# An eight-layer transformer kernel: gated sums split between VectorE and GpSimd, attention and tree seams reordered, and a new order of the expert layer

## The chip, the cores and the metric

The kernel runs on the 8 cores of one Trainium2 chip. Each core has its own part of the batch and never talks to another. The time is device microseconds of one execution, that of the slowest core. A core has five engines that run side by side and meet at semaphores: TensorE (PE; its weight loads are PEld), VectorE (DVE), ScalarE (ACT), GpSimd (POOL) and SyncE (SP), which here only starts the transfers.

## What is computed

A stream `x` of 32 sequences, 128 tokens, 128 features goes through eight layers, each `x = x + layer(layernorm(x))`; `ctx` is 77 tokens a sequence.

```python
x = x + L0_xattn(ln(x), ctx)   # 16 heads of 8
x = x + L0_ffn(ln(x))          # 8 decision trees of depth 7: silu(logits) on the path taken
x = x + L1_xattn(ln(x), ctx)   # 16 heads, scores clipped to +-100, keys masked
x = x + L1_ffn(ln(x))          # 16 experts of 64, best 2 of 4 groups, best 4 experts, and a shared one
x = x + L2_xattn(ln(x), ctx)   # slots: 3 rounds of attention and a GRU cell
x = x + L2_ffn(ln(x))          # 8 experts, the best 2 by a gate
x = x + L3_xattn(ln(x), ctx)   # one head, masked
x = x + L3_ffn(ln(x))          # token mix, squared relu, sigmoid gate
```

The layer that the largest edit touches:

```python
logits = einsum('bsd,ed->bse', x, gate_w) + gate_b
keep = one_hot(top_k(logits, 2)[1], 8).sum(-2)
gate = softmax(where(keep > 0, logits, -inf))
expert_out = einsum('bsd,edo->bseo', x, expert_w) + expert_b
out = einsum('bseo,bse->bso', expert_out, gate)
```

## The kernel before

A core holds four sequences (`SEQS`) in two pairs (`PAIRS`, g = 0 and 1); `cols(g)` are the 256 columns of a pair. Everything is fp32 but for masks and the expert weights' three bf16 parts. `x` stays in SBUF, tokens on partitions. All weights are loaded at the start, so transfers play no part after 50 us.

Each layer is a `Phase` with a function for each engine. An engine runs its part of all phases one behind the other, in the order written by hand; there is no planner. Only semaphores (`wait_ge`) tie the engines together, and an engine that waits holds all that is behind it. PSUM's eight banks are given out by hand too.

Between two layers stands the same seam, for each pair (L233 to L303): `add` on VectorE adds the layer's result to `x`, then takes means and variances (`statistics`), GpSimd raises the variance to -1/2 (`power`), VectorE makes `xn` (`normalise`), TensorE turns it (`turn`), ScalarE copies it to `xnT` (`take_turned`). Where TensorE would idle, `keep_clock` (L225) has it multiply a tile of zeros into a free bank: `BETWEEN` = 26 of them at a seam.

**Attention** (`HeadsAttention`, runs 0 and 1; run 1 has `follows` and clips). A unit i of 8 is half the heads of a sequence. TensorE makes `scores`, VectorE the largest and the differences (`softmax`, L654), ScalarE the `exps`, TensorE turns the powers (`turn_powers`), ScalarE copies them (`take_powers`), TensorE sums the values (`sum_values`). In run 0 VectorE subtracts the largest (L674), in run 1 GpSimd does (`subtract`, L681), unit 0 still within the tree's part. After the sums of a sequence ScalarE copies them (`take_sums`), VectorE divides them (`divide`, L889), TensorE turns the heads (`turn_heads`) and projects them (`project_out`), VectorE adds. In run 0 ScalarE loads the table of Silu (`load_table`, L223) when the last exps are issued, at i = 5.

**Tree** (`TreeFFN`): 16 steps of two chunks: `logits`, VectorE's `decisions`, `count` of right turns, ScalarE's `silu`, VectorE's `mask`, `product`. Parts of both neighbours are woven in: `self.before` finishes the attention ahead, `self.after` begins the one behind (`project_q`, `scores` of units 0 and 1).

**Expert layer** (`MoeFFN`): per pair 9 `up` products of 256 columns, taken by ScalarE with Relu (`rectify`) and squared in place (`square`); meanwhile VectorE routes (27 steps: `score_groups`, `rank_groups`, `find_experts`, `share_out`), its result is turned (`turn_parts`), spread over the rows of the units by a product (`spread_weights`, banks 2 and 3), multiplied in by VectorE (`weigh`), and `product` sums up. The ups use banks 0 and 1 in turn:

```python
if m >= 2:
    pe.wait_ge(self.relu_ready, m - 1)
nc.tensor.matmul(bank[:, self.UP + m % 2, cols(0)], ...
```

**Slots** (`SlotAttention`) begin with 26 idle matmuls, the turn of pair 1 and 10 more; untouched.

**Gated layer** (`GatedFFN`): TensorE turns both pairs, makes the gate's logits of all sequences (`route`, L2054), then for each sequence j two products of 512 columns (`products`, L2064): the 8 experts' outputs in two banks, three sequences at a time. VectorE ranks the logits by comparing all pairs (`count_larger`, 5 instructions of up to 256 columns) and makes `gate`. For each j VectorE multiplies experts 0 to 3 by their gates in one instruction (L2151), ScalarE experts 4 to 7 in four (L2113), GpSimd adds both halves (L2163, 512 columns), and TensorE sums the four left over by a product with the identity (L2079) and adds the biases (L2083). The fourth sequence's products wait for the first one's bank. VectorE then adds pair by pair into `x` (L301).

**Last attention** (`ContextAttention`): 26 idle matmuls, the turns of both pairs, scores.

## Time and profile before

| | us |
|---|---|
| three runs | 230.82, 233.57, 233.76; median 233.57 |
| profiled execution, its own time | 233.57 |
| its span, slowest core (7) | 231.8 |
| spans of all cores | 224.6 to 231.8 |
| core 7: TensorE busy | 214.1 (92%) |
| VectorE, ScalarE, GpSimd busy | 148.2, 109.6, 47.6 |

The span is from the first to the last instruction of a core; the rest of an execution's own time (1.8 us) lies around it. TensorE's busy time holds 36.1 us of idle matmuls, so a busy TensorE is not one that works. PEclk is the clock granted to TensorE as a share of 2.4 GHz. In the timeline a row is: start, duration, engine, line, operation, out<-in with shapes, count, and in brackets how long the engine idled before it and who ended that.

### The profile page before, as it was taken

How to read it: one execution, taken by the hardware profiler on the slowest of the kernel's cores; microseconds unless marked ns; L12 is line 12 of the kernel's file. 1: busy time of each engine (PE TensorE's matmuls, PEld its weight loads, DVE VectorE, ACT ScalarE, POOL GpSimd, SP SyncE). 2: the span in 40 equal slices, each digit the busy share in tenths (PEclk: the TensorE clock that was granted, in tenths of full speed). 3: DMA queues.
4: the chain of work that ended last, by engine and by line, in shares of the span. 5: the costliest groups of instructions: out<-in, count | busy, mean ns of one | idle time of the engine just before them, and what ended most of it. 6: DMA issues, size and time to landing. Idle time of an engine off the chain costs nothing.

```text
span 231.8 us, 3757 instructions; the slowest of 8 cores (224.6 to 231.8 us)
## 1 busy us (share of the span) xinstructions
PE 214.1 (92%) x1277; PEld 168.9 (73%) x1277; DVE 148.2 (64%) x502; ACT 109.6 (47%) x290; POOL 47.6 (21%) x77
## 2 busy tenths in 40 slices
PE   8869997999999969997989988999999989999994
PEld 5548887978878757887756846978787764788872
DVE  5497586177688688956476664356677667255662
ACT  2557758334445567556454631556665513403122
POOL 5291401010010255343010011203021121720110
PEclk9999999589999999999999999999999999888888
DMA  6999300000000000000000000000000000000001
GB/s 123 274 324 334 106 3 3 0 0 0 3 0 1 0 0 4 0 4 0 0 1 3 0 0 0 3 0 0 1 4 0 0 3 0 0 0 4 0 0 45
DMA packets 3067, 7.21 MB, mean 31 GB/s; under 512 B 283, under 2 KB 2075, under 8 KB 2664
## 3 DMA queue, kind: packets, MB, share of 16 engines
q1 hardware_dynamic: 3048, 6.97, 10.0%
q8 instruction: 10, 0.16, 0.3%
q14 instruction: 9, 0.07, 0.1%
HBM read 6.71 MB, written 0.26 MB: 30 GB/s over the span
## 4 chain that ended last, share of the span: by engine, by line
PE 70%; DVE 15%; ACT 7%; issue 5%; POOL 2%; POOLq 0%; DVEq 0%; ACTq 0%
PE bank L229 8%; PE bank L775 8%; PE bank L643 6%; PE bank L998 6%; PE bank L1017 5%; PE bank L761 4%; PE bank L1375 4%; PE bank L2064 3%; PE bank L1346 3%; ACT slots_powers L1837 2%; PE bank L2079 2%; PE bank L275 2%; PE bank L1705 1%; DVE xn L266 1%; PE bank L1008 1%
## 5 line engine op out<-in xcount | busy, mean ns | idle before, releaser
L229 PE MATMUL bank<-idle 128*128 128x256 bf16 x255 | 36.1, 301 | 1.0 <-POOL rms_eps L373 1.0
L229 PEld LDWEIGHTS bank<-idle 128*128 128x128 bf16 x255 | 27.2, 108 | 7.4 <-POOL rms_eps L373 1.0
L258 POOL TENSOR_TENSOR ln_rstd<-ln_shifted_var,minus_half 128x2 f32<-128x2 f32 x16 | 11.2, 702 | 97.7 <-DVE ln_shifted_var L252 97.7
L775 PEld LDWEIGHTS bank<-x_v,head_powersT 128*128 128x128 f32 x192 | 25.4, 200 | 0.6
L775 PE MATMUL bank<-x_v,head_powersT 128*128 128x36 f32 x192 | 25.7, 276 | 0.0
L843 ACT COPY head_powersT<-bank 128x384 f32<-128x384 f32 x32 | 15.2, 481 | 14.0 <-PE bank L761 13.9
L1068 ACT ACTIVATE wide<-bank,w_tree_in 128x256 f32<-128x256 f32 (+1 forms) x32 | 13.5, 471 | 15.9 <-DVE tree_decide L1102 15.9
L761 PE MATMUL bank<-w_first,head_powers 128*128 128x128 f32 x96 | 16.0, 279 | 5.2 <-ACT head_powersT L843 2.6
L643 PE MATMUL bank<-x_own_kT,head_qT 128*128 128x308 f32 x64 | 19.5, 426 | 0.7 <-ACT head_qT L713 0.5
L998 PE MATMUL bank<-xnT,w_tree_in 128*128 128x256 f32 (+1 forms) x64 | 18.9, 416 | 0.3 <-ACT wide L1068 0.3
L761 PEld LDWEIGHTS bank<-w_first,head_powers 128*128 128x128 f32 x96 | 11.9, 151 | 8.4 <-issue 3.6
L1017 PE MATMUL bank<-wide,w_tree_out 128*128 128x256 f32 (+1 forms) x64 | 16.5, 379 | 0.0
L1113 DVE SCALAR_TENSOR_TENSOR wide<-bank,w_tree_in,wide 128x256 f32<-128x256 f32 (+1 forms) x32 | 14.0, 479 | 1.6 <-ACT wide L1068 0.5
L998 PEld LDWEIGHTS bank<-xnT,w_tree_in 128*128 128x128 f32 (+1 forms) x64 | 12.5, 207 | 2.7 <-ACT wide L1068 1.1
L643 PEld LDWEIGHTS bank<-x_own_kT,head_qT 128*128 128x128 f32 x64 | 11.0, 190 | 3.7 <-issue 0.8
L266 DVE TENSOR_SCALAR xn<-x_stream,ln_mean_var,ln_rstd 128x128 f32<-128x128 f32 x32 | 11.3, 393 | 3.5 <-POOL ln_rstd L258 3.5
L681 POOL TENSOR_TENSOR head_below<-head_below,head_largest 128x616 f32<-128x616 f32 x8 | 9.8, 1220 | 14.9 <-DVE head_largest L670 14.9
L835 ACT ACTIVATE head_powers<-head_below 128x616 f32<-128x616 f32 x16 | 11.6, 727 | 2.1 <-POOL head_below L681 1.9
L301 DVE TENSOR_TENSOR x_stream<-bank,x_stream 128x256 f32<-128x256 f32 x14 | 5.9, 422 | 10.4 <-PE bank L2083 4.7
L1102 DVE TENSOR_SCALAR tree_decide<-bank,w_tree_in 128x256 bf16<-128x256 f32 x16 | 7.7, 483 | 7.0 <-PE bank L998 6.9
L1017 PEld LDWEIGHTS bank<-wide,w_tree_out 128*128 128x128 f32 (+1 forms) x64 | 10.9, 190 | 1.0
L1375 PE MATMUL bank<-wide,w_moe 128*128 128x256 f32 x36 | 9.8, 395 | 1.1 <-ACT wide L1444 0.8
(250 smaller groups left out, 412.1 us busy)
## 6 DMA issues: line engine op xcount, KB each, us to landing
w_moe<-in_moe SPq DMA_DIRECT2D x1, 1184.0 KB, 16.6
w_tree_in<-in_tree_in SPq DMA_DIRECT2D x1, 1029.0 KB, 9.7
w_tree_out<-in_tree_out SPq DMA_DIRECT2D x1, 1024.0 KB, 12.7
w_gated<-in_gated SPq DMA_DIRECT2D x1, 584.0 KB, 17.4
w_slots<-in_slots SPq DMA_DIRECT2D x1, 580.0 KB, 13.9
w_masks<-in_masks SPq DMA_DIRECT2D x1, 335.8 KB, 10.1
w_x<-in_x SPq DMA_DIRECT2D x1, 323.5 KB, 6.6
x_stream<-in_x SPq DMA_DIRECT2D x2, 128.0 KB, 4.3
```

The costliest lines, as they stand in the source:

```text
L229: self.nc.tensor.matmul(self.bank[:, bank, cols(0)], self.idle[:, :], self.idle[:, 0:1].broadcast_to([128, PAIR * TOK]), start=True, stop= ...
L266: last = self.nc.vector.tensor_scalar(self.xn[:, j, :], self.x[:, j, :], self.mean_var[:, j, 0:1], self.rstd[:, j:j + 1], ALU.subtract, AL ...
L643: last = chip.nc.tensor.matmul(chip.bank[:, self.SCORES + quad, 0:QUAD * KEYS], buf.qT[:, quad, seq(j)], self.context.own_kT[:, j, :, :] . ...
L761: last = nc.tensor.transpose(bank[:, self.TURNED + g, c * TOK:(c + 1) * TOK], padded[:, at:at + 128], chip.ident[:, :])
L775: last = nc.tensor.matmul(bank[:, self.SUMS, self.WIDTH * part:self.WIDTH * (part + 1)], buf.powersT[:, part, c * TOK:(c + 1) * TOK], self ...
L835: nc.scalar.activation(buf.powers[:, i % 2, :, 0:KEYS], buf.below[:, i % 2, :, :], ACT.Exp, scale=self.SCALE).then_inc(self.buf.powers_rea ...
L843: nc.scalar.copy(buf.powersT[:, q % QUADS, :], bank[:, self.TURNED + g, 0:self.CHUNKS * TOK])\
L998: nc.tensor.matmul(bank[0:m, self.IN + k % self.IN_BANKS, cols(0)], w_in[:, at:at + m], chip.xnT[:, cols(g)], start=True, stop=True)\
L1017: nc.tensor.matmul(bank[:, self.OUT[g], cols(0)], w_out[0:m, t, c, :], self.masked[0:m, k % self.BUFFERS, cols(g)], start=(k % self.PER == ...
L1068: nc.scalar.activation(self.act_of[0:m, k % self.BUFFERS, cols(g)], bank[0:m, self.IN + k % self.IN_BANKS, cols(0)], ACT.Silu, bias=b_in[0 ...
L1113: nc.vector.scalar_tensor_tensor(out=self.masked[0:m, k % self.BUFFERS, cols(g)], in0=bank[0:m, self.COUNT + c, cols(0)], scalar=target[0: ...
L1375: nc.tensor.matmul(bank[:, self.OUT[g], cols(0)], w["w_down"][:, k, :], self.units[:, k, cols(g)], start=(n == 0), stop=(n == self.C - 1))\
```

## The change

- Run 1's units 0 and 7: VectorE subtracts the largest itself, in `softmax`; GpSimd does units 1 to 6.
- End of run 1: `sum_values(6, 0)` ahead of `turn_powers(7, 0)` on TensorE; the exps of unit 7 between the two `take_powers` of unit 6 on ScalarE.
- End of run 0: the table load moves from i = 5 to i = 7, behind the copy of `xnT`. End of the tree: the table load of Exp goes ahead of the squares and the last copy.
- Tree: `scores(0)` of run 1 goes ahead of product 14, behind the last count.
- Expert layer: pair 0's ups use four banks (two of them the spreads'), 12 of 15 idle matmuls go, `turn(1)` ahead of the first product, parts of pair 1 turned ahead of `product(1, 0)`, ups of pair 1 in another order, `square(0, 1)` ahead of the routing's exps on ScalarE, `divide` inside `score_groups` on VectorE, `take_out(1)` ahead of the slots' copy.
- Gated layer: the best two come from the top-8 and its index instructions; VectorE multiplies experts 0 to 3 one by one and adds each to `x` at once; ScalarE scales experts 4 to 7 as before; GpSimd sums these for sequences 0 to 2 down to one tile; VectorE adds that to `x` for pair 0 in one instruction, TensorE adds it up for sequences 2 (one tile) and 3 (four tiles) on top of the biases. Statistics of pair 0 stand between VectorE's last four pieces. A product of the first sequence stands between the two halves of the gate's logits.
- Last attention: 18 idle matmuls instead of 26.

The diff, cut:

```diff
 softmax, clipped:
+            if i in (0, self.UNITS - 1):
+                dve.wait_ge(buf.largest_ready, self.unit(i) + 1)
+                dve.wait_ge(buf.below_ready, self.unit(i))
+                nc.vector.tensor_tensor(out=below, in0=below, in1=bc(largest, 3, KEYS),
+                                        op=ALU.subtract).then_inc(buf.below_ready, 1)
 attention, scalar:
+            elif i == self.UNITS - 2 and self.follows:
+                exps(self.UNITS - 1)
             take_powers(i, 1)
             if i == 7:
                 chip.take_turned(act, self.p + 1, 0, BESIDE)
+                if self.next_table:
+                    chip.load_table(self.next_table)
...
-            if i == self.UNITS - 3:
+            if i == self.UNITS - 3 and not self.follows:
                 exps(self.UNITS - 1)
-                if self.next_table:
-                    chip.load_table(self.next_table)
 tree, tensor:
             count(step)
+            if step == self.CHUNKS // 2 - 1:
+                pe.wait_ge(self.act_ready, self.CHUNKS)
+                self.after.scores(pe, 0)
             if step:
                 product(step - 1)
...
-        pe.wait_ge(self.act_ready, self.CHUNKS)
-        self.after.scores(pe, 0)
         product(self.CHUNKS // 2 - 1)
 expert layer, tensor:
+        chip.keep_clock(pe, 3, self.PARTS)
+        chip.turn(pe, self.p, 1, BESIDE)
         product(0, 0)
-        chip.keep_clock(pe, 4, self.SPREAD)
-        chip.turn(pe, self.p, 1, BESIDE)
-        chip.keep_clock(pe, 4, self.SPREAD)
         self.route(pe, 1)
         up(1, 0)
         up(1, 1)
-        chip.keep_clock(pe, 3, self.SPREAD)
         turn_parts(0)
...
 gated layer, tensor:
+        chip.turn(pe, self.p, 0, TURN[0])
         w.wait(pe)
-        route()
-        for j in range(self.Y_BANKS):
-            products(j)
+        route(0)
+        chip.turn(pe, self.p, 1, TURN[1])
+        products(0)
+        route(1)
+        for at in range(1, 4):
+            products(at)
         turn_gates()
-        products(self.Y_BANKS)
+        products(4)
+        products(5)
         for j in range(SEQS):
-            add_up(j)
+            biases(j)
+        for at in (6, 7, 8):
+            products(at)
+        add_up(2, self.HALF, self.HALF + 1)
+        add_up(3, self.HALF, GATED)
 gated layer, vector:
+        def take(j, e):
+            dve.wait_ge(self.y_ready, self.y_made(j, e))
+            if e:
+                dve.wait_ge(self.by_vector, self.vector_done(j, e - 1))
+            nc.vector.scalar_tensor_tensor(
+                out=chip.x[:, j, :], in0=self.place(j, e), scalar=self.gate[:, j, e:e + 1],
+                in1=chip.x[:, j, :], op0=ALU.mult, op1=ALU.add).then_inc(self.by_vector, 1)
 last attention:
-        chip.keep_clock(pe, chip.BETWEEN, 4)
+        chip.keep_clock(pe, 18, 4)
```

The 16 pieces of `take` run in this order: (0, 0), (1, 0), (0, 1), (1, 1) and so on to (1, 3), then (2, 0) to (2, 3); the merge and the add of pair 0; then (3, 0) to (3, 3) with the statistics of pair 0 between them; then the add of pair 1. The product of 512 columns is one of `PIECES`; the last two are of 256.

## Rows read from the trace of the kernel before

**Rows 1.** List of cores: span, mean granted TensorE clock.

```profile
core 0: 228.2 us, clock 0.985
core 1: 224.6 us, clock 1.000
...
core 7: 231.8 us, clock 0.958
```

**Rows 2.** Windows of core 7: busy us of PE, PEld, DVE, ACT, POOL, then PEclk.

```profile
41.00:43.00 2.00, 2.00 (x12) 2.00 (x10) 0.00 (x0) 0.37 (x1) 0.00 (x0) 0.50 0.00 0
200.00:220.00 20.00, 19.61 (x135) 16.25 (x134) 10.03 (x59) 3.07 (x14) 3.46 (x5) 0.81 0.00 1
```

**Rows 3.** Windows of core 0.

```profile
200.00:220.00 20.00, 18.79 (x150) 15.60 (x150) 12.11 (x68) 3.42 (x14) 4.32 (x7) 1.00 0.00 1
```

**Rows 4.** Timeline of core 7, end of run 0 and the tree.

```profile
36.72 1.28 ACT L223 ACT_TABLE_LOAD   x1
...
38.12 0.26 ACT L851 COPY head_raw<-bank 128x144 f32<-128x144 f32 x1
...
38.90 0.52 PE L761 MATMUL bank<-w_first,head_powers 128*128 128x128 f32 x3 [1.36 <-ACT head_powersT L843]
...
52.79 0.59 DVE L266 TENSOR_SCALAR xn<-x_stream,ln_mean_var,ln_rstd 128x128 f32<-128x128 f32 x2
```

**Rows 5.** Timeline of core 1, the same places.

```profile
37.78 0.52 PE L761 MATMUL bank<-w_first,head_powers 128*128 128x128 f32 x3 [1.36 <-ACT head_powersT L843]
...
48.97 0.59 DVE L266 TENSOR_SCALAR xn<-x_stream,ln_mean_var,ln_rstd 128x128 f32<-128x128 f32 x2
```

**Rows 6.** Timeline of core 7, end of the tree.

```profile
77.76 0.99 DVE L723 TENSOR_SCALAR head_qT<-bank,w_x 32x256 f32<-32x256 f32 x2
...
82.44 0.42 DVE L301 TENSOR_TENSOR x_stream<-bank,x_stream 128x256 f32<-128x256 f32 x1 [0.43 <-PE bank L294]
```

**Rows 7.** The chain that ended last, there: start, us, what.

```profile
79.01 1.27 PE bank L643 x4
...
81.15 1.04 PE bank L643 x4
```

**Rows 8.** Groups by line and form, core 7: busy us, mean ns, idle before.

```profile
L681 POOL TENSOR_TENSOR head_below<-head_below,head_largest 128x616 f32<-128x616 f32 x8 | 9.8, 1220 | 14.9 <-DVE head_largest L670 14.9
...
L674 DVE TENSOR_TENSOR head_below<-bank,head_largest 128x616 f32<-128x616 f32 x8 | 6.4, 799 | 0.3
...
L892 DVE TENSOR_TENSOR head_out<-head_raw,head_inverse 128x128 f32<-128x128 f32 x8 | 2.5, 309 | 0.3
```

**Rows 9.** Timeline of core 7, end of run 1 and the expert layer.

```profile
106.28 0.42 DVE L301 TENSOR_TENSOR x_stream<-bank,x_stream 128x256 f32<-128x256 f32 x1
...
111.83 0.59 PE L1241 MATMUL bank<-w_moe,xnT 128*128 128x16 f32 x4
...
116.75 0.42 DVE L301 TENSOR_TENSOR x_stream<-bank,x_stream 128x256 f32<-128x256 f32 x1 [0.82 <-PE bank L704]
...
125.06 1.28 DVE L1500 TENSOR_TENSOR wide<-wide,bank 128x512 f32<-128x512 f32 x2 [0.70 <-ACT wide L1449]
...
131.57 0.19 DVE L1336 TENSOR_TENSOR moe_parts<-moe_rest,moe_parts 128x32 bf16<-128x32 f32 x1
...
134.15 0.61 PE L1364 MATMUL bank<-moe_partsT,w_masks 48*128 48x256 bf16 x4 [0.46 <-ACT moe_partsT L1454]
...
141.16 0.44 PE L294 MATMUL bank<-w_first,outT 128*128 128x128 f32 x2 [0.74 <-ACT outT L288]
```

**Rows 10.** Timeline of core 0, the gated layer and the next seam.

```profile
191.44 0.19 DVE L2130 TENSOR_TENSOR gated_logit<-bank,w_gated 128x32 f32<-128x32 f32 x1 [1.67 <-PE bank L2054]
...
194.68 0.19 DVE L2145 TENSOR_TENSOR gated_gate<-gated_kept,gated_total 128x32 f32<-128x32 f32 x1
...
204.58 0.42 DVE L301 TENSOR_TENSOR x_stream<-bank,x_stream 128x256 f32<-128x256 f32 x1 [1.56 <-PE bank L2083]
...
206.86 0.60 DVE L266 TENSOR_SCALAR xn<-x_stream,ln_mean_var,ln_rstd 128x128 f32<-128x128 f32 x2 [0.33 <-POOL ln_rstd L258]
```

265 lines of the change are left out of this document (161 added, 104 removed).

## The prediction

> **What bounds the kernel now.** I read the list of cores first. The eight cores do the same work and still end 7 us apart: core 1 at a mean granted clock of 1.000 needs 224.6 us, core 0 at 0.985 needs 228.2, core 7 at 0.958 needs 231.8 [rows 1]. The time is that of the slowest core, so the windows of core 7 come next. They show two slow stretches: 0.50 (the 1.2 GHz level) around 41 to 43 us, 0.81 from 200 us to the end [rows 2]. Core 0 has the first and not the second: in 200 to 220 us its clock is 1.00 [rows 3]. So the 0.81 stretch costs 231.8 - 228.2 = 3.6 us. The first is priced by setting core 7 beside core 1, which never falls: the same product after TensorE's pause stands at 38.90 and 37.78 (1.12 apart, a later start), the same normalisation in the tree at 52.79 and 48.97 (3.82 apart) [rows 4, 5]. The fall costs 3.82 - 1.12 = 2.7 us. It comes some 2 us after a pause of 1.36 us in TensorE, of which both cores have one; only core 7 falls, so the pause is on an edge.
>
> Third, the timeline. TensorE is busy 92% of the span, but at each seam between two layers it waits for a chain VectorE, GpSimd, VectorE (variance, power, normalise) or for ScalarE, and idle matmuls fill part of it. The change works on five such seams, so I go through them in order. Core 7's timeline serves until 142 us, core 0's for the gated layer, since there it is free of the 0.81.
>
> **1. End of the first attention.** ScalarE loads the Silu table at 36.72 for 1.28 us, and its next work starts at 38.12 [rows 4]: 1.40 us during which the copies that TensorE waits for stand still. That is the pause of 1.36. After the change the load follows the copy of xnT of the tree. The copies move up by 1.4. The load then sits before the last copy of sums (ScalarE would be idle there otherwise): copy of xnT ends at about 40.2, load and its carrier take 1.4 to 1.5, so the sums are taken at 41.7 where an undisturbed clock gave 42.5. Net -0.8 (bounds: 0 if the load moves whole onto the path, -1.4 if it is hidden whole). Behind it wait the division, the first decision and the first silu. With the pause gone, TensorE is nearly continuous until 41 us, and I take the fall of the clock as gone: -2.7 (bounds 0 and -2.7; there is no third outcome). ScalarE's table is priced otherwise by the Trainium skill, page "ScalarE: Activation LUTs", section "What ACT_TABLE_LOAD costs": 1283 ns for the load and about 1380 ns of drain. Its first figure agrees with the row; by the whole 2.66 us the sums would be taken at 42.9 and the -0.8 would be +0.4. The measured gap of 1.40 decides against it; it is a rival below.
>
> **2. End of the tree.** Scores of unit 0 move ahead of product 14. They need the q rows that VectorE writes at 77.76 to 78.75 [rows 6]; in the chain of before they start at 79.01 [rows 7]. So they can start at 78.8, 0.2 earlier, and product 14 now waits behind them. Unit 0's subtraction goes from GpSimd (1.22) to VectorE (0.80) [rows 8]. Both help unit 0 by 0.6. But the turn back of the second pair is behind scores 0, two products and scores 1 in TensorE's order: a scores step takes 1.04, a pair of products of 256 columns 81.15 - 79.01 - 1.27 = 0.87 [rows 7], so 78.83 + 1.04 + 0.87 + 0.87 + 1.04 = 82.65. The turn takes 0.4, and VectorE's add comes at 83.07 where it was 82.44 [rows 6]. The softmax of unit 1 stands behind that add and its statistics, and TensorE waits for unit 1 before it goes on with scores 3. So unit 1 decides, and this seam loses 0.6 (bounds -0.6, if unit 0 decides, and +1.0, with VectorE's subtraction late too).
>
> **3. End of the second attention.** GpSimd no longer subtracts unit 7; VectorE does, ahead of the add of pair 0, which stood at 106.28 [rows 9] and moves to 107.1. The exps of unit 7 come behind a copy, so ScalarE takes the sums and makes TensorE's first copy without waiting for unit 7, and TensorE's pause there shortens. VectorE's chain now decides: from an add to the end of its second normalisation 206.86 + 0.60 - 204.58 = 2.9 pass where no power is late [rows 10], so 110.0. Turn 0.44, copy 0.4 and a semaphore behind it: the routing product at 111.05 instead of 111.83 [rows 9]. -0.8 (bounds -1.2 and +0.8: the whole subtraction on the path with nothing given back).
>
> **4. Expert layer.** Before, VectorE's division of the last heads stands behind the group scores, and its add of pair 1 waits 0.82 us more for the projection [rows 9]. After, the division is three steps in; the turned heads come at 113.5, the projection ends at 115.0, and VectorE reaches the add at 115.15 without a wait, 1.6 earlier than 116.75. xnT of pair 1 gains more, as ups on four banks and the squares are out of ScalarE's way: routing of pair 1 is answered at 120.2, and the first weighing starts at 122.1, not 125.06. From there to the last part of pair 1 (131.57 + 0.19) lie 6.7 us of VectorE work that doesn't change, so the parts are ready at 128.85. Before, TensorE then still had a product and ups in hand and spread the weights only at 134.15, 2.4 after the parts [rows 9]. After, I add its work from 122.2 on (six ups and eight products at 0.43, half of the 0.87 above; two spreads at 0.35) to 128.9, and with turn, copy and spread it is at 129.8: 134.15 - 129.8 = 4.35, of which 0.8 was point 3. So -3.55. Twelve of the fifteen idle matmuls go with it; they filled waits that the earlier parts close, and one pause of about 0.9 us stays, ahead of the turn of pair 1. Last, the copy of the second output goes ahead of the copy of the slots: the turn back at 141.16, which waits 0.74 for it [rows 9], gains 0.65. Together -4.2 (bounds -5 and -1; the latter if ScalarE sets the pace of the second half and only the add's wait of 0.8 and part of the last swap stay).
>
> **5. Gated layer, core 0's clock.** TensorE now does a turn and a product ahead of the second routing product: 512 columns cost what two products of 256 did, 0.87, and the turn 0.44; less the 0.4 of waiting that they fill, the logits come 0.9 later, at 192.4. The chain to the gates was 191.44 to 194.87 [rows 10]. The new one has 10 waited steps at about 0.22 (0.19 and a semaphore, as the last) and 8 instructions that don't wait, at 0.1: 3.0. No row shows it in this form; bounds 2.4 and 3.6. Gates at 195.4, 0.5 later than before. Then VectorE multiplies and adds 16 pieces of 128x128 into x. No row has this form; the nearest is the head division's 0.31 [rows 8]. I take 0.29 where pieces alternate and 0.33 where each waits for the last: eight and four give 3.6, so 199.1; merge and add of pair 0 with their waits to 200.1; four pieces (1.2) with pair 0's statistics between them (1.1) to 202.4. The add of pair 1 to the end of its normalisation is the 2.9 of point 3, so 205.3 against 207.46 [rows 10]. -2.1. TensorE saves 11 matmuls on ident and keeps 18 idle ones, which end before VectorE's chain does; ScalarE's 16 pieces (0.3 each, as VectorE's) and the copy of gates end at 201.2; GpSimd's nine additions (1.22 for 616 columns [rows 8], a fifth of that and a fixed part: say 0.4 each) at 200.4. Both are covered by VectorE; without that cover ScalarE would cost nothing until 1.2 us later. Bounds: pieces at 0.25 give -2.8, at 0.45 +0.3.
>
> One rule speaks against this part. No row has a VectorE addition of two SBUF tiles beside a GpSimd one in this layer. The Trainium skill, page "SBUF — State Buffer", section "Who interferes with whom", says that a VectorE instruction with two SBUF inputs and a GpSimd instruction reading SBUF block each other for a whole instruction. By it the merge could wait one GpSimd addition; the sum would be up to 0.4 higher. I leave it out of the sum, since the piece after the merge waits for its product until 200.3 in any case.
>
> **Sum.** At core 0's clock: -0.8 - 2.7 + 0.6 - 0.8 - 4.2 - 2.1 = -10.0, so 228.2 - 10.0 = 218.2. Core 7 has the 0.81 stretch on top. It began near 197.5 us there; if it comes at the same time, 21 us of the program are left instead of 34, and it costs 3.6 x 21/34 = 2.2: span 220.4. The profiled execution took 233.57 for a span of 231.8, 1.8 outside, and is itself the median of the three runs (230.82 to 233.76). Forecast 222.2.
>
> **Rivals.**
> A: the clock still falls to 0.50 in the tree (the edge in rows 4 and 5 is not only that pause; TensorE stays thin before it). 222.2 + 2.7 = 224.9. Against it: the pause goes from 1.36 to about 0.1. Chance 0.15.
> B: VectorE's pieces in the gated layer run at 0.40 instead of 0.30, through waits and settling: 16 x 0.1 = 1.6, 223.8. The layer then gains little. Chance 0.15.
> C: the expert layer is paced by ScalarE, not by order and banks, so there the change does not do what it says: +3.2, 225.4. For it: 18 rectifies, ten squares and the copies fill most of ScalarE; against it: in 124 to 133 us both engines show waits for each other. Chance 0.10.
> D: the 0.81 stretch doesn't come, or comes on no core long enough to matter: 220.0. Chance 0.07.
> E: the table load holds ScalarE for the drain too, +1.2, 223.4, as the page cited above would have it. Chance 0.03.
> F, the other side: with idle matmuls gone, TensorE falls to 0.50 in the expert layer and doesn't come back. The first fall cost 2.7 us for about 6.6 us at 0.50, 0.41 per us. It eats the gain of 11.4 once it lasts 28 us, from 117 to 145, and from 39 us on the kernel is slower by over 2%. For it: the pause ahead of the turn of pair 1. Against it: TensorE is busy throughout afterwards, and it climbed back after 6.6 us the first time. Chance 0.03.
> The forecast keeps 0.47.
>
> **Numbers.** About 2% is what a measurement of this kernel can tell from no change, so same is 228.9 to 238.2. Below it lie the forecast, B, D, E, most of A and C: 0.87. Two of A, B, C together, or half of F, make same: 0.10; slower 0.03. The range goes from D and a larger gain in point 4 (218.5) to A and C together (228.1).
>
> **What would show it.** Right: no window of core 7 under 0.9 between 37 and 50 us; TensorE's pause at the first attention's end under 0.3; unit 1's softmax after the tree later against unit 0's by about 1.2; the routing product to the last turn back of the expert layer 25.1 instead of 29.3; first logits to the end of the next normalisation 13.0 instead of 16.0 on a core at 1.00. Wrong: a 0.50 stretch anywhere from 37 us on, pieces over 0.35 each, or ScalarE busy without a wait from the ninth rectify to the last.

## The result

The changed kernel takes 221.50 us (median of four executions, 221.14 to 221.55), the kernel before 233.64 (median of four, 230.82 to 233.76). The ratio of the means compared is 0.9475 with a 95% interval of 0.9457 to 0.9494; against the kernel's lowest time of 230.82 it would be 0.960. Executions in which one die is over 1% longer than the other at a lower clock, or which are over 1.5% above the fastest of their kernel, are left out of what is compared: the 230.82 here, and below 233.77 (table load back), 240.84 (scores 0 back), 228.28 (gated layer back), 232.92 (before, table load moved) and 13 of 29 of the kernel before. The forecast was 222.2, the range 218.5 to 228.1. The execution profiled took 221.55 for a span of 219.7, and its slowest core is core 3. Here is the list of cores (beside [rows 1]):

```profile
core 0: 219.4 us, clock 0.992
core 1: 217.7 us, clock 1.000
core 3: 219.7 us, clock 0.989
```

Core 1 is again undisturbed, 217.7 instead of 224.6. The slowest core is now only 2 us behind it, where it was 7.2. The windows of core 3 say what the 2 us are (they answer to [rows 2, 3]):

```profile
core 3: us, PE busy (x) PEld busy (x) DVE busy (x) ACT busy (x) POOL busy (x), PEclk, DMA share, GB/s
43.00:50.00 7.00, 6.74 (x35) 5.10 (x35) 5.67 (x21) 3.58 (x9) 0.69 (x1) 1.00 0.00 0
84.00:86.00 2.00, 1.51 (x7) 1.10 (x8) 1.77 (x4) 1.36 (x3) 0.24 (x2) 0.81 0.00 0
86.00:88.00 2.00, 2.00 (x7) 1.35 (x6) 0.33 (x1) 0.10 (x1) 1.09 (x1) 0.50 0.03 8
88.00:90.00 2.00, 2.00 (x16) 1.95 (x15) 1.67 (x4) 1.45 (x3) 0.56 (x1) 0.84 0.00 0
200.00:215.00 15.00, 13.97 (x107) 11.14 (x106) 9.68 (x49) 4.42 (x18) 1.62 (x4) 1.00 0.01 1
```

Neither slow stretch of before is left, the 0.50 at 41 us or the 0.81 from 200 us on, on any core. A new fall to 0.50 (1.2 GHz) stands at 85 to 89 us, on cores 0, 3 and 5, and cores 4 and 6 have one around 13 us, as core 3 had before. So the total was forecast well, but out of partly wrong terms: the 2.2 us kept for the 0.81 stretch were never paid, and 1.4 that nobody asked for were.

**End of the first attention** (core 1, timeline; beside [rows 4, 5]):

```profile
36.78 0.52 PE L766 MATMUL bank<-w_first,head_powers 128*128 128x128 f32 x3 [0.33 <-ACT head_powersT L852]
...
39.52 1.28 ACT L223 ACT_TABLE_LOAD   x1
...
40.92 0.26 ACT L860 COPY head_raw<-bank 128x144 f32<-128x144 f32 x1
...
48.49 0.60 DVE L266 TENSOR_SCALAR xn<-x_stream,ln_mean_var,ln_rstd 128x128 f32<-128x128 f32 x2
```

TensorE's pause is 0.33 where it was 1.36. (The change also takes three idle matmuls away here, which its list ahead of the prediction leaves out; they come up with the first experiment.) The table load stands in front of the copy of the sums, which starts 1.40 after the load does. The Trainium skill, page "ScalarE: Activation LUTs", section "What ACT_TABLE_LOAD costs", has 2.66 us for a load with its drain; a copy that reads PSUM 1.40 after the load's start says otherwise here, as it did before the change.

**End of the tree** (core 1; beside [rows 6, 7]):

```profile
73.45 0.99 DVE L728 TENSOR_SCALAR head_qT<-bank,w_x 32x256 f32<-32x256 f32 x2
74.70 1.27 PE L643 MATMUL bank<-x_own_kT,head_qT 128*128 128x308 f32 x4 [0.90 <-DVE head_qT L728]
...
79.00 0.42 DVE L301 TENSOR_TENSOR x_stream<-bank,x_stream 128x256 f32<-128x256 f32 x1 [0.46 <-PE bank L294]
...
81.95 1.49 DVE L266 TENSOR_SCALAR xn<-x_stream,ln_mean_var,ln_rstd 128x128 f32<-128x128 f32 x2
82.11 1.25 POOL L686 TENSOR_TENSOR head_below<-head_below,head_largest 128x616 f32<-128x616 f32 x1 [0.90 <-DVE head_largest L670]
...
83.39 0.73 ACT L844 ACTIVATE head_powers<-head_below 128x616 f32<-128x616 f32 x1 [1.59 <-POOL head_below L686]
83.50 0.44 PE L275 MATMUL bank<-w_first,xn 128*128 128x128 f32 x2 [0.79 <-DVE xn L266]
```

The last two rows are what to see: unit 1's exps start 9.94 us after the q rows (9.07 before, on every core), and TensorE waits 0.79 for `xn` of pair 1. Scores of unit 0 made TensorE wait 0.90 as well.

**Expert layer** (core 1; beside [rows 9]), from unit 7's differences over the two routing products to the last turn back:

```profile
101.10 0.86 DVE L665 SCALAR_TENSOR_TENSOR head_below<-bank,x_limit 128x308 f32<-128x308 f32 x2 [1.30 <-PE bank L643]
...
107.45 0.59 PE L1246 MATMUL bank<-w_moe,xnT 128*128 128x16 f32 x4
...
118.90 0.69 DVE L1506 TENSOR_TENSOR wide<-wide,bank 128x512 f32<-128x512 f32 x1 [0.52 <-PE bank L1373]
...
125.45 0.19 DVE L1343 TENSOR_TENSOR moe_parts<-moe_rest,moe_parts 128x32 bf16<-128x32 f32 x1
...
126.99 0.61 PE L1373 MATMUL bank<-moe_partsT,w_masks 48*128 48x256 bf16 x4
...
133.51 0.44 PE L294 MATMUL bank<-w_first,outT 128*128 128x128 f32 x2 [0.25 <-ACT outT L288]
```

**Gated layer** (core 1; beside [rows 10]):

```profile
184.61 0.19 DVE L2174 TENSOR_TENSOR gated_logit<-bank,w_gated 128x32 f32<-128x32 f32 x1 [2.28 <-PE bank L2076]
187.19 0.19 DVE L2196 TENSOR_TENSOR gated_gate<-gated_kept,gated_total 128x32 f32<-128x32 f32 x1
...
187.42 2.16 DVE L2204 SCALAR_TENSOR_TENSOR x_stream<-bank,gated_gate,x_stream 128x128 f32<-128x128 f32 x8
...
188.13 0.97 POOL L2247 TENSOR_TENSOR wide<-wide 128x128 f32<-128x128 f32 x2 [6.43 <-ACT wide L2145]
...
189.80 1.72 DVE L2204 SCALAR_TENSOR_TENSOR x_stream<-bank,gated_gate,x_stream 128x128 f32<-128x128 f32 x4 [0.22 <-PE bank L2088]
...
191.03 1.13 POOL L2247 TENSOR_TENSOR wide<-wide 128x128 f32<-128x128 f32 x2
...
191.43 0.42 DVE L2215 TENSOR_TENSOR x_stream<-x_stream,wide 128x256 f32<-128x256 f32 x1
...
194.29 0.42 DVE L301 TENSOR_TENSOR x_stream<-bank,x_stream 128x256 f32<-128x256 f32 x1
...
196.57 0.60 DVE L266 TENSOR_SCALAR xn<-x_stream,ln_mean_var,ln_rstd 128x128 f32<-128x128 f32 x2 [0.33 <-POOL ln_rstd L258]
```

A piece lasts 0.33 to 0.35. Where two chains alternate the pieces follow each other at 0.27 (2.16 for eight). Where each adds to the one before it, they start 0.46 apart, at 189.80, 190.25, 190.71 and 191.17 (1.72 for four). From the logits to the end of the normalisation: 197.17 - 184.61 = 12.56, where core 1 took 16.02 before.

Set side by side between fixed points, core 1 (clock 1.000 in both profiles) gives the account that the experiments are held against. All in us; each row is the distance between two instructions of the timeline:

| stretch | before | after | difference | forecast |
|---|---|---|---|---|
| exps of unit 1, first attention, to the q rows for the second | 56.91 | 56.06 | -0.85 | -0.8 |
| q rows to exps of unit 1 | 9.07 | 9.94 | +0.87 | +0.6 |
| exps of unit 1 to unit 7's differences | 17.71 | 17.71 | 0 | 0 |
| unit 7's differences to the first routing product | 7.29 | 6.35 | -0.94 | -0.8 |
| routing product to the last turn back | 29.33 | 26.06 | -3.27 | -4.2 |
| last turn back to the gated layer's logits | 50.47 | 51.10 | +0.63 | +0.9 |
| logits to the end of pair 1's normalisation | 16.02 | 12.56 | -3.46 | -3.0 |
| from there to the end | 18.85 | 18.62 | -0.23 | 0 |

The sum is -7.25 (forecast -7.3). These distances repeat within 0.04 on all cores that the clock leaves alone. What a fall costs shows in the same rows on the other cores: the first fall of before 2.69 (59.60 instead of 56.91, five cores), the new one 1.3 to 1.4 (19.02 to 19.11 instead of 17.71, cores 0, 3 and 5), the 0.81 stretch 3.2 to 3.6 in the last two rows (cores 2, 3, 6 and 7; 3.4 on core 7).

### The profile page after: what moved, and what is told of

It reads as the page before. It is cut to its first block, busy times and chain, and to the rows that moved or that the text cites. A ratio compares the mean times of both kernels' runs of the same rounds, so it can differ in the third digit from the quotient of the medians.

```text
span 219.7 us, 3712 instructions; the slowest of 8 cores (217.5 to 219.7 us)
## 1 busy us (share of the span) xinstructions
PE 202.6 (92%) x1234; PEld 159.9 (73%) x1234; DVE 151.2 (69%) x526; ACT 109.8 (50%) x290; POOL 44.4 (20%) x80
## 4 chain that ended last, share of the span: by engine, by line
PE 63%; DVE 20%; ACT 8%; issue 5%; POOL 2%; POOLq 0%; ACTq 0%; DVEq 0%
PE bank L780 8%; PE bank L643 6%; PE bank L229 6%; PE bank L1028 5%; PE bank L1009 5%; PE bank L766 5%; PE bank L1384 4%; ACT slots_powers L1842 2%; PE bank L1354 2%; PE bank L275 2%; PE bank L2088 2%; DVE xn L266 2%; PE bank L1710 2%; DVE ln_stats L243 1%; DVE x_stream L301 1%
## 5 line engine op out<-in xcount | busy, mean ns | idle before, releaser
L229 PE MATMUL bank<-idle 128*128 128x256 bf16 x232 | 30.8, 290 | 1.0 <-POOL rms_eps L373 1.0
L229 PEld LDWEIGHTS bank<-idle 128*128 128x128 bf16 x232 | 24.0, 104 | 5.8 <-POOL rms_eps L373 1.0
L780 PEld LDWEIGHTS bank<-x_v,head_powersT 128*128 128x128 f32 x192 | 24.5, 194 | 0.8 <-issue 0.3
L780 PE MATMUL bank<-x_v,head_powersT 128*128 128x36 f32 x192 | 24.8, 270 | 0.0
L643 PE MATMUL bank<-x_own_kT,head_qT 128*128 128x308 f32 x64 | 20.5, 445 | 1.6 <-DVE head_qT L728 1.4
L1009 PE MATMUL bank<-xnT,w_tree_in 128*128 128x256 f32 (+1 forms) x64 | 17.3, 385 | 0.3 <-ACT wide L1080 0.2
L766 PEld LDWEIGHTS bank<-w_first,head_powers 128*128 128x128 f32 x96 | 12.2, 154 | 5.2 <-ACT head_powers L844 1.8
L643 PEld LDWEIGHTS bank<-x_own_kT,head_qT 128*128 128x128 f32 x64 | 11.5, 198 | 4.6 <-issue 2.1
L1009 PEld LDWEIGHTS bank<-xnT,w_tree_in 128*128 128x128 f32 (+1 forms) x64 | 11.4, 189 | 2.8 <-ACT wide L1080 1.5
L275 PE MATMUL bank<-w_first,xn 128*128 128x128 f32 x32 | 6.7, 292 | 4.8 <-DVE xn L266 4.7
L665 DVE SCALAR_TENSOR_TENSOR head_below<-bank,x_limit 128x308 f32<-128x308 f32 x16 | 6.9, 472 | 4.6 <-PE bank L643 4.6
```

The lines of the kernel that those rows point to most:

```text
L229: self.nc.tensor.matmul(self.bank[:, bank, cols(0)], self.idle[:, :], self.idle[:, 0:1].broadcast_to([128, PAIR * TOK]), start=True, stop= ...
L643: last = chip.nc.tensor.matmul(chip.bank[:, self.SCORES + quad, 0:QUAD * KEYS], buf.qT[:, quad, seq(j)], self.context.own_kT[:, j, :, :] . ...
L766: last = nc.tensor.transpose(bank[:, self.TURNED + g, c * TOK:(c + 1) * TOK], padded[:, at:at + 128], chip.ident[:, :])
L780: last = nc.tensor.matmul(bank[:, self.SUMS, self.WIDTH * part:self.WIDTH * (part + 1)], buf.powersT[:, part, c * TOK:(c + 1) * TOK], self ...
L1009: nc.tensor.matmul(bank[0:m, self.IN + k % self.IN_BANKS, cols(0)], w_in[:, at:at + m], chip.xnT[:, cols(g)], start=True, stop=True)\
```

## Experiments

Every kernel below differs from the changed kernel in the one thing named, but for one that starts from the kernel before, and the last two, which join several. The times are medians and ranges of the executions compared. The last column counts, over those executions, the cores whose mean granted clock was 0.995 or more: how often a core got through without a fall, but for one in the last 4 us that most cores have in every profile and that leaves the mean above that.

| kernel | us | ratio to before | slowest span, mean | cores at 0.995 or more |
|---|---|---|---|---|
| changed | 221.50 (221.14-221.55) | 0.9475 | 219.6 | 6 of 32 |
| table load back | 226.92 (226.48-226.98) | 0.974 [0.966, 0.982] | 225.1 | 0 of 32 |
| scores 0 back | 220.86 (219.80-220.90) | 0.949 [0.938, 0.960] | 218.8 | 12 of 32 |
| gated layer back | 228.36 (228.16-228.69) | 0.982 [0.970, 0.993] | 226.6 | 1 of 24 |
| expert layer back | 224.72 (224.69-224.76) | 0.965 [0.957, 0.973] | 222.9 | 13 of 32 |
| 26 idle matmuls | 221.83 (221.48-223.64) | 0.958 [0.948, 0.968] | 220.4 | 9 of 32 |
| subtractions back | 220.13 (220.08-220.33) | 0.948 [0.940, 0.956] | 218.4 | 27 of 32 |
| two banks for ups | 221.94 (221.76-222.25) | 0.956 [0.948, 0.965] | 220.2 | 16 of 32 |
| idle ahead of scores 0 | 221.24 (221.19-221.64) | 0.954 [0.945, 0.962] | 219.5 | 9 of 32 |
| idle ahead of the turn | 221.00 (220.59-221.77) | 0.960 [0.957, 0.962] | 219.3 | 22 of 32 |
| before, table load moved | 228.75 (228.30-230.23) | 0.994 [0.990, 0.997] | 227.2 | 23 of 72 |
| old tree's end | 219.48 (219.28-219.91) | 0.953 [0.951, 0.956] | 217.8 | 29 of 40 |
| same, start filled | 219.32 (219.14-219.38) | 0.953 [0.950, 0.955] | 217.5 | 40 of 40 |

Rows two to five ran on one chip, the next four on another, the last four on a third. The kernel before has medians of 232.9, 231.7 and 230.4 there and spreads by 2 to 3 us, so the ratios are wide and not to be set against each other across groups; the other kernels' own times spread by 0.1 to 1.3 us, but by 2.2 with 26 idle matmuls and 1.9 with the table load moved alone. The changed kernel itself was timed in a run of its own, so differences to its 221.50 carry what chips differ by; the distances between instructions don't.

**The table load.** 

```diff
             if i == self.UNITS - 3:
+                if self.next_table:
+                    chip.load_table(self.next_table)
```

> The changed kernel with ScalarE's table load of the first attention back at unit 5; all else as changed. My theory (points 1 of the prediction): the load stops the copies that TensorE waits for, its pause before the last turn of powers grows from 0.33 to about 1.4 us, and on cores that have the pause on the edge the granted clock falls to 0.50 around 41 to 47 us again. So the normalisation in the tree comes 0.8 us later on cores whose clock holds and 3.5 later on those whose clock falls; the slowest core and the time rise by 2 to 3.5 us: 223.5 to 225. Rival (the pause does not make the fall, something else of the change took it away): 1.00 throughout 36 to 50 us, +0.8 at most, 222.3. Rival (the load is free either way): 221.5.

It was 5.4 slower, more than any of the theories had. Windows of core 0:

```profile
38.00:42.00 4.00, 3.37 (x25) 3.40 (x25) 1.06 (x4) 2.20 (x6) 0.00 (x0) 0.79 0.01 4
42.00:48.00 6.00, 6.00 (x25) 5.14 (x25) 1.82 (x5) 1.89 (x6) 0.00 (x0) 0.57 0.00 0
...
88.00:92.00 4.00, 3.80 (x15) 2.97 (x15) 1.85 (x4) 1.11 (x4) 1.22 (x1) 0.57 0.02 4
```

The pause is back, but longer than before: 1.70 on all cores, not 1.36. The reason is a part of the change that its list leaves out. `keep_clock(pe, 3, self.SCORES)` ahead of `turn_powers(7, 0)` now stands under `if self.follows`, so run 0 has lost three idle matmuls. Here they are in the kernel before (core 5), and after them the pause in this kernel (core 5), which hasn't got them:

```profile
36.49 0.49 PE L229 MATMUL bank<-idle 128*128 128x256 bf16 x3
```

```profile
38.28 0.52 PE L766 MATMUL bank<-w_first,head_powers 128*128 128x128 f32 x3 [1.70 <-ACT head_powersT L852]
```

So this kernel is not the first attention's end of before. The fall behind the pause is back too, on seven of eight cores of the profile where it was five; core 5, which escaped it, measures 56.92 for the first row of the account, +0.86. Cores 0 and 2 measure 59.60 and 59.57, so there the two prices of point 1 hold. But the other five measure 60.98 to 61.19: their fall starts near 38 us, lasts to 50 and costs 4.1 to 4.3, not 2.7. With the longer pause more cores fall, and longer. Whether the three idle matmuls alone make that difference wasn't tried. What the expectation also left out: the fall at 41 us does not take the place of the one at 86. Five cores have both, and the later one costs 1.2 to 2.0 on four of them; on core 3 it lasts from 90 to 112 us and costs 8.6. That core is the slowest of the execution profiled, 233.77 us with a span of 232.0. None of the 32 cores compared got through. The place was tried from the other side as well, the load moved alone in the kernel before:

```diff
             if i == 7:
                 chip.take_turned(act, self.p + 1, 0, BESIDE)
+                if self.next_table:
+                    chip.load_table(self.next_table)
```

> The kernel before with one part of the change alone: ScalarE's table load of the first attention goes behind the copy of xnT of the tree. Theory: no core falls to 0.50 at 41 to 48 us, and a core that fell there gains 3.5 us, one that did not 0.8; nothing else changes, so the stretch at 0.81 after 200 us stays (in some cores) and the slowest core has it: 233.6 - 3.5 = 230.1 (229.5 to 231). Rival (the fall is not of this pause): 232.8.

```profile
42.00:48.00 6.00, 5.09 (x26) 3.67 (x26) 4.75 (x19) 2.77 (x8) 0.69 (x1) 1.00 0.00 0
...
110.00:112.00 2.00, 2.00 (x8) 1.82 (x8) 1.75 (x9) 0.28 (x1) 0.00 (x0) 0.50 0.00 0
...
200.00:215.00 15.00, 14.33 (x115) 12.05 (x115) 8.79 (x49) 2.76 (x12) 1.71 (x3) 1.00 0.01 2
```

(core 1). This kernel keeps the three idle matmuls. All eight cores keep 1.00 from 40 to 50 us and measure 56.06, as in the changed kernel, so going without them costs nothing there: the pause made that fall, shown from both sides. The time, 228.75, is below the range expected, and gains only 1.6 against the 230.4 of the kernel before on this chip. Two of the cores have a new fall at 110 us, worth 1.95 in the expert layer (a second routing product 12.2 after the first instead of 10.25). The expected 0.81 was not in this profile. The chip of this group shows less of it (in the kernel before, 2 of 56 cores compared have a mean clock under 0.97, on the chip of the first group 13 of 32), so nothing more is to be read from that.

**The gated layer.** The layer's class (`GatedFFN`, `count_larger`) and the 26 idle matmuls of before, in place of the new ones:

```diff
-        chip.keep_clock(pe, 18, 4)
+        chip.keep_clock(pe, chip.BETWEEN, 4)
```

> The changed kernel with the gated layer of before (whole class, and 26 idle matmuls instead of 18 in the layer after). My theory (point 5, as the trace of after corrects it): the new layer is worth 2.85 us on a core at 1.00, so 224.3 (224.0 to 224.7) where the clock holds. Rival (the new layer with fewer matmuls is also what keeps the clock from falling to 0.81 at 200 us): the 0.81 stretch comes back on some cores and adds 3.6: 226 to 228.

The rival is right as well as the theory. Core 3, windows:

```profile
185.00:190.00 5.00, 4.89 (x15) 2.50 (x16) 3.79 (x14) 0.99 (x5) 0.00 (x0) 1.00 0.00 0
190.00:195.00 5.00, 5.00 (x20) 2.82 (x19) 1.97 (x3) 4.02 (x15) 3.71 (x3) 0.81 0.01 3
195.00:200.00 5.00, 5.00 (x30) 4.21 (x29) 1.31 (x9) 0.00 (x0) 1.97 (x2) 0.81 0.00 0
```

Core 1, which stays at 1.00, ends at 220.5, 2.8 behind 217.7, and its rows from the last turn back on are those of before (50.47, 16.03); six of the cores go to 0.81 around 190 us and pay 3.7 to 3.9 on top. The profiles of the three kernels run with it on the same chip, which have the new layer, show no 0.81. Whether the eight idle matmuls have a part in it was tried by that line alone, with the new layer:

> The changed kernel with 26 idle matmuls again, not 18, ahead of the first turn of the last attention; the new gated layer stays. Theory: the stretch at 0.81 in the run with the gated layer of before starts between 190 and 195 us, ahead of these idle matmuls, so it is that layer's own matmuls that bring it; here it stays away, the turn of pair 0 comes 0.6 us later, the turn of pair 1 at most 0.1 to 0.2 later, and the time is 221.7 (221.4 to 222.2). Rival (the eight idle matmuls tip it): 0.81 from 195 us to the end on some cores, 224 or more.

No core was at 0.81 in the profile, none had a mean clock under 0.97 in any execution (17 of 24 had with the old layer), and all rows of the account are those of the changed kernel (core 5 has the fall at 86 us). The stretch so comes with the layer itself, but not always: four cores of the kernel before go without it. Which part of the layer brings it (it has 16 matmuls on `ident` where the new one has 5) was not separated. Nor is the new layer proof against every loss: in the execution of 240.84 us with scores 0 back, which has it, four cores have mean clocks of 0.84 to 0.91, and no trace shows where they lost.

**The expert layer.** The orders of TensorE and ScalarE, the two banks, the division's place and the fifteen idle matmuls of before:

```diff
-        chip.keep_clock(pe, 3, self.PARTS)
-        chip.turn(pe, self.p, 1, BESIDE)
         product(0, 0)
+        chip.keep_clock(pe, 4, self.SPREAD)
+        chip.turn(pe, self.p, 1, BESIDE)
+        chip.keep_clock(pe, 4, self.SPREAD)
```

> The changed kernel with the expert layer of before (order of TensorE and ScalarE, two banks for ups, division behind the group scores, fifteen idle matmuls). My theory (point 4, corrected by the trace of after): the layer is worth 3.3 us on a core at 1.00; routing product to last turn back goes from 26.06 to 29.3, the time to 224.8 (224.4 to 225.2). Rival (its idle matmuls and pauses also set the clock later on: the 0.81 stretch after 200 us comes back with them): 227 or more. Rival (ScalarE paced it and the order gave little): under 223.

The theory holds to 0.1: core 1 has its first routing product at 109.19 and the last turn back here, 29.33 later:

```profile
138.52 0.44 PE L294 MATMUL bank<-w_first,outT 128*128 128x128 f32 x2 [0.74 <-ACT outT L288]
```

Its fifteen idle matmuls bring no 0.81 with them. The banks by themselves:

```diff
-    AHEAD = 4
+    AHEAD = 2
```

> The changed kernel with two banks for the ups of the expert layer for both pairs, in the new order. Theory: the order (division three steps in, no idle matmuls, products behind ups) carries most of the layer's 3.3 us, the banks 0.5 to 1.0: routing product to last turn back 26.6 to 27.1 instead of 26.06, time 222.2. Rival (the new order stands on the four banks, as each up would wait for a rectify): the whole 3.3 gone, 224.7 or more. Second rival (banks worth nothing): 221.5.

The distance is 26.37, +0.31, less than expected; the rest, which is the orders, the division's place and the idle matmuls left out, carries nine tenths of the layer's gain.

**The tree's end: what the new order costs, and why the clock falls behind it.** First the order alone, put back:

```diff
             if step == self.CHUNKS // 2 - 1:
-                pe.wait_ge(self.act_ready, self.CHUNKS)
-                self.after.scores(pe, 0)
...
+        pe.wait_ge(self.act_ready, self.CHUNKS)
+        self.after.scores(pe, 0)
         product(self.CHUNKS // 2 - 1)
```

> The changed kernel with scores of unit 0 back behind the last product of the tree; VectorE keeps the subtraction. My theory (point 2): with scores 0 ahead, the turn back and VectorE's add of pair 1 come later and unit 1 decides, so the changed order costs 0.6 us; put back, the add comes about 0.4 to 0.9 earlier and the time falls to 220.9 (220.5 to 221.2). With product 14 in TensorE's wait for the q rows, its pause of 0.9 us goes; if that pause makes the new fall to 0.50 at 85 us on cores 0, 3 and 5, the slowest core gains another 1.6: 219.5. Rival (unit 0 decides, the new order gains): 222.1.

Then the subtractions alone:

```diff
-            if i in (0, self.UNITS - 1):
...
-            for i in range(1, self.UNITS - 1):
+            for i in range(1, self.UNITS):
                 self.subtract(pool, i)
...
         self.after.aside.aside_gpsimd(pool)
+        self.after.subtract(pool, 0)
```

> The changed kernel with the subtractions of units 0 and 7 of the second attention back on GpSimd. Theory (points 2 and 3): in the tree's seam unit 1 decides, so unit 0's softmax comes 0.45 later and nothing follows from it; at the end of the attention unit 7's softmax comes 0.45 later and VectorE's add of pair 0 0.8 earlier, and which of the two TensorE waits for last decides: I expect the routing product 0.2 to 0.4 later, 221.8. Rival (VectorE's 0.8 us ahead of the add was what the seam waited for): routing product 0.4 earlier and 221.1.

Core 1 of the kernel with scores 0 back, then of that with both subtractions on GpSimd:

```profile
74.06 0.99 DVE L728 TENSOR_SCALAR head_qT<-bank,w_x 32x256 f32<-32x256 f32 x2
...
75.31 1.27 PE L643 MATMUL bank<-x_own_kT,head_qT 128*128 128x308 f32 x4
...
83.45 0.72 ACT L844 ACTIVATE head_powers<-head_below 128x616 f32<-128x616 f32 x1 [1.04 <-POOL head_below L686]
83.56 0.44 PE L275 MATMUL bank<-w_first,xn 128*128 128x128 f32 x2 [0.24 <-DVE xn L266]
```

```profile
74.45 0.99 DVE L723 TENSOR_SCALAR head_qT<-bank,w_x 32x256 f32<-32x256 f32 x2
75.70 1.27 PE L643 MATMUL bank<-x_own_kT,head_qT 128*128 128x308 f32 x4 [0.90 <-DVE head_qT L723]
...
84.40 0.72 ACT L839 ACTIVATE head_powers<-head_below 128x616 f32<-128x616 f32 x1 [1.14 <-POOL head_below L681]
84.50 0.44 PE L275 MATMUL bank<-w_first,xn 128*128 128x128 f32 x2 [0.33 <-DVE xn L266]
```

With scores 0 back, unit 1's exps come after 9.39, 0.55 earlier, and the time is 0.64 lower, as expected for the order alone. With the subtractions back it is 9.95, so unit 0's subtraction is hidden there, as expected. At the end of the attention the rival is right: the routing product comes 6.14 after unit 7's differences instead of 6.35, since VectorE's 0.8 stood in front of its add. That the second kernel gains 1.4 us in time cannot come from 0.2: its profile has no fall at 86 us. Nor has the first one's, though its time shows no such gain. My first reading was the pause of 0.90 ahead of scores 0:

```diff
                 pe.wait_ge(self.act_ready, self.CHUNKS)
+                chip.keep_clock(pe, 7, self.after.SCORES)
                 self.after.scores(pe, 0)
```

> The changed kernel with seven idle matmuls in TensorE's wait of 0.90 us ahead of scores 0 at the tree's end. Theory: that pause, which the kernel with scores 0 behind the last product does not have, is what lets the granted clock fall to 0.50 around 86 us on cores 0, 3 and 5; filled, the fall goes (1.00 on all cores in 84 to 92 us) and the slowest core gains 1.0 to 1.6: 220.2 (219.8 to 220.6), while the order itself still costs its 0.5. Rival (the later pauses of 0.8 us ahead of the turn of pair 1, or the edge, decide): falls at 86 us on some cores and 221.5.

That reading fails: cores 3, 4 and 7 have 0.50 at 86 us with that pause filled, and core 0 has it at 110 us. (Unit 1 comes 0.16 earlier with it, at 9.78; why isn't shown.) What the two profiles without the fall share is the other pause, ahead of the turn of pair 1: 0.24 and 0.33, not 0.79.

```diff
             if i == 0 and self.follows:
+                chip.keep_clock(pe, 6, self.TURNED)
                 chip.turn(pe, self.p, 1, self.turn_bank(1))
```

> The changed kernel with six idle matmuls in TensorE's other pause of 0.79 us, the one ahead of the turn of pair 1 behind unit 0 (83.50 us on core 1). The two runs without a fall at 86 us (scores 0 put back; subtractions on GpSimd) have this pause at 0.24 and 0.33 us, the runs with falls all have it at 0.79, and filling the earlier pause of 0.90 changed nothing. Theory: this pause is what lets the clock fall to 0.50; filled, 1.00 on all cores in 84 to 92 us, no span over 218.8, time 220.1 (219.6 to 220.6). Rival (the idle matmuls don't count, the whole thin stretch since 73 us does): falls on two or three cores again, 221.3 to 221.8.

```profile
86.00:88.00 2.00, 2.00 (x15) 1.72 (x14) 1.22 (x4) 1.11 (x3) 1.22 (x1) 1.00 0.00 0
...
110.00:112.00 2.00, 2.00 (x6) 1.49 (x5) 1.66 (x11) 0.83 (x3) 0.00 (x0) 0.50 0.00 0
112.00:114.00 2.00, 2.00 (x11) 1.54 (x10) 0.60 (x4) 1.14 (x3) 0.00 (x0) 0.68 0.00 0
```

(core 4). The fall at 86 us is gone from all cores, and 22 of 32 get through where 6 did. But cores 4 and 7 now fall at 110 us, ahead of pair 1's routing, and pay 1.29 there, so the slowest core gains only 0.3, and the time of 221.00 lies above the range expected. The pause decides the fall at 86; what decides the one at 110 stays open. TensorE is busy throughout 105 to 110 us in it.

Which cores fall is not random. Six profiles have the pause at 0.79 and the table load in its new place: 48 cores. Thirteen of them had fallen around 13 us already, and none of these falls at 86. Of the other 35, 18 start the turn of pair 1 at 83.87 us or later, counted from the core's own start, and 15 of these fall; 17 start it earlier, and none falls (the line between the groups is read off these same rows). With the pause filled six cores are in the later group, and none falls: 0 of 6 against 15 of 18. The first fall of before looks alike: the five cores that reach the product behind the pause at 38.55 to 38.90 fall, two at 37.78 and 38.35 do not, nor does core 3 (38.98), which had fallen at 13. Why the moment and an earlier fall matter isn't shown.

By this the profile with scores 0 back is no evidence for the pause. Seven of its cores had fallen around 13 us, and the eighth starts the turn at 82.92. In its other executions some cores end at 218.9 to 219.1 with a mean clock of 0.990 or 0.991, 0.9 or more behind all cores of the profile, whose falls are only the early ones.

**Two kernels made from this.** The tree's end of before, with all else changed (the diffs of "scores 0 back" and "subtractions back" together):

> The changed kernel with the tree's end as before: scores 0 behind the last product, and the subtractions of units 0 and 7 on GpSimd. The other parts stay. Theory from the single runs on clean cores: from the q rows to unit 1's softmax 9.07 us again (9.94 changed, 9.39 with scores back alone), unit 7 to the routing product 6.14 instead of 6.35, and no fall at 86 us, so 217.7 - 0.9 - 0.2 = 216.6 on a clean core and 218.4 to 219.2 for the time. Rival (with less waiting in the seam, another pause or the 0.81 stretch decides): over 220.

The distances are 9.07 and 6.14, core 1 ends at 216.5, and 219.48 is 2.0 less than the changed kernel; a little over the range expected. Three cores of its profile still run at 0.50 around 13 to 15 us, so the last one fills the wait there:

```diff
             self.scores(pe, 0)
+            chip.keep_clock(pe, 12, self.SCORES + 2)
             chip.turn(pe, self.p, 1, self.turn_bank(1))
```

> The kernel of the previous run, with twelve idle matmuls in TensorE's first long wait (1.7 us ahead of the turn of pair 1 of the first attention, at 10.7 us). In many profiles some cores run at 0.50 from 12 to 15.6 us, right behind it. Theory: filled, that fall goes on all cores, and since the slowest core of a run without other falls is one that had it (217.8 to 218.0 against 217.1 to 217.5), the time is 0.5 to 0.8 lower: 218.0 (217.6 to 218.6). Rival (the thin stretch from 9 to 15 us decides, or the slowest core is set by its own start): no change beyond 0.2.

```profile
core 0: 217.4 us, clock 1.000
core 1: 217.6 us, clock 0.998
```

No core falls any more ahead of its last 4 us in the profile, and in none of five executions is a core's mean clock under 0.998. The time gains 0.16, inside the two ranges' overlap: the rival holds, the fall costs 0.3 to 0.6 between the exps of units 0 and 1 (3.42 and 3.72 against 3.11), but the cores' starts differ by more. It is the fastest kernel of the case, 219.32.

## Why the prediction came out

**Point 1, the first attention's end: right in both terms.** -0.85 where -0.8 was forecast, and the fall's 2.69 where 2.7 was. The price of a fall taken from two cores of one profile held for all five cores that had it there. It is the price of that fall and not of the place: with the pause at 1.70, five cores paid 4.1 to 4.3. The pause was to end under 0.3, at about 0.1; it is 0.33, as the three idle matmuls that went from there were not in the account.

**Point 2, the tree's end: right in sign and reason, +0.87 instead of +0.6.** Unit 1 decides. The order alone makes the whole 0.87 (9.95 with the subtraction on GpSimd), the subtraction alone 0.32 (9.39 against 9.07), both together no more than the order. Most of the 0.25 that the term lacked is its first step: scores 0 were to start 0.2 earlier, and start 1.25 after the q rows' first instruction, as they did before (79.01 and 77.76 in [rows 6, 7]). What was missed is the pause of 0.79 that both make together, and the fall behind it: rival A with its place wrong. It had been asked of the tree only. A 0.50 stretch anywhere from 37 us on was one of the prediction's own signs of being wrong, and it came.

**Point 3, the second attention's end: -0.94 for -0.8.** Here the whole gain, 1.15, comes with the new orders of TensorE and ScalarE, which no run undid or set apart; the account of the clean cores is all there is for them. The subtraction, taken as the part that helps, costs 0.21.

**Point 4, the expert layer: the term was mis-sized, -3.27 for -4.2.** Where it went is read from the rows above. The first weighing comes 11.45 us after the routing product and was forecast at 11.05; before it was 13.23 [rows 9]. TensorE spreads the weights 1.35 after the parts, forecast 0.95. The swap at the end gives 0.5 for 0.65. In each, the forecast closed a wait by subtraction and took the next wait behind it as none. That the order and not ScalarE paces the layer was right, and rival C is out. Rival F, a fall in this layer from the pause ahead of the turn of pair 1, did not come either, though the pause is 1.01 us (at 115.11 on core 1) where 0.9 was forecast.

**Point 5, the gated layer: -2.8 for -2.1.** Logits 0.6 later, not 0.9, and the gates' chain 2.58 between its two rows, 2.8 to its end, for 3.0. The eight alternating pieces came at 0.27 for 0.29. The four that each wait for the last were taken at 0.33 and came 0.46 apart, so the first twelve took 4.0 (187.42 to the merge at 191.43) for 3.6. The last four, with the statistics between them, gave it back: 1.9 for 2.3. The pair-1 add stands at 9.68 after the logits, forecast 10.0. Against before, the chain to the gates is 0.66 shorter (2.77 for 3.43) and the way from the gates to the add of pair 1 2.8 shorter (6.91 for 9.71). That is the account of the clean cores; the edits inside the layer were not undone one by one.

**The 0.81 stretch: the step that failed.** The forecast had it come at the same time whatever the layer does and charged 2.2 for the rest of the program. It comes back with the old gated layer (six of eight cores of the profile) and is in none of the eleven profiles with the new one, which is rival D, given 0.07. The new fall, 1.3 on core 3, and 0.9 less from the expert layer fill most of the hole. Forecast from core 7 to core 7 was 231.8 to 220.4, -11.4; measured are -7.25, -2.7 and -3.4 (core 7 before), and +1.3 (core 3 after), or -12.05, for 231.8 to 219.7. The right total rests on errors of opposite sign, and that is luck.

## What to carry to other kernels

Price each edit on a core whose clock stays up, between two fixed instructions, and price the falls apart: here such distances repeat within 0.04 us, while the time of a kernel holds both. A pause of under a microsecond in TensorE can cost more through the clock than by itself (0.79 did at the tree's end, while 1.01 in the expert layer did not), and a fall taken away at one place can turn up at the next thin one, so count the cores that get through over several executions, not one profile. And before a profile without a fall is taken as proof, look whether its cores reach the place as late as those that fell in the others. Put a part back and compare its rows with those of before, as a pause of 1.70 where 1.36 was due told here of an edit that nobody had listed. Of a change with several parts, undo each: two of the parts here (scores of unit 0 ahead, subtractions on VectorE) cost 1.1 us and a fall together, and leaving them out beats both kernels, 219.5 (219.3 with the start filled) against 221.5 and 233.6. The 1.1 are from clean cores; the changed kernel itself wasn't timed on that chip.

## What the runs showed of the hardware

- One core of a die can be at 0.81 beside one at 1.00. In the run with the old gated layer, cores 0 and 1 keep 1.00 past 190 us while cores 2 and 3 are at 0.81 to the end; before the change it was cores 2 and 3, and 6 and 7. The Trainium skill, page "TensorE: Matmul & The Clock Gate", section "Seeing it yourself", has the whole die go to 13/16 once three of its cores run dense matmuls. The level agrees with the trace (0.81), and eight cores do run matmuls in the gated layer; that the whole die goes does not agree, and here cores went in neighbouring pairs.
- The normalisation of a pair takes VectorE 0.60 by itself and 1.49 beside GpSimd's subtraction of 1.25 (81.95 and 82.11 in the rows above), from the first to the end of the second instruction; the second of the two alone takes 1.24 where it takes 0.34 elsewhere. It is part of why `xn` is late in the tree's end, before and after the change. The Trainium skill, page "SBUF — State Buffer", section "Who interferes with whom", has one of the two engines hold a shared pair of ports for a whole instruction; the two rows agree with that.
- VectorE's merge of two SBUF tiles was not held up by GpSimd's additions (0.42, as an addition from PSUM), though one ran beside it. The same section of the Trainium skill's page "SBUF — State Buffer" has a VectorE instruction with two SBUF inputs contend with a GpSimd one that reads SBUF, by which the prediction put up to 0.4 of waiting on the merge and left it out of its sum. What the rows show is the other side: GpSimd's pair of additions at 191.03 took 1.13, the pair at 188.13 with no merge beside it 0.97.
- A fall to 0.50 cost 0.3 to 0.6 us at the program's start, 1.0 to 2.0 in the second attention (one of 22 us there 8.6), 1.3 to 2.0 in the expert layer, and 2.7 or 4.1 to 4.3 at the first attention's end.
- A VectorE piece that adds into what the one before it wrote follows it at 0.46 us, though it lasts only 0.35; two such chains in turn follow at 0.27 a piece.
